# Contracting the path product of a graph layer over 128 rows instead of 64

**Profile.** How to read it: one execution, slowest core, us unless ns; L and a number is a source line. 1 busy time by engine, 2 the same in 40 slices (tenths; PEclk the granted TensorE clock), 3 DMA queues, 4 the chain that set the end, 5 groups by cost and what they waited for, 6 DMA issues and landing times. The chain is left out here.

```text
span 10771.5 us, 295622 instructions
## 1 busy us (share of the span) xinstructions
PE 9736.8 (90%) x73830; PEld 8438.2 (78%) x73831; DVE 7150.4 (66%) x20458; ACT 4613.9 (43%) x11021; POOL 4048.2 (38%) x3959
## 2 busy tenths in 40 slices
PE   5399999999788888989998999798886999999999
PEld 4298888888677778968888999688775997777776
DVE  9577777777687888995557999666555663333333
ACT  0076666767566661042225666433554222222222
POOL 0077777777444441007770000000774003333332
PEclk9999999999899999999999999799999995555555
DMA  9966666666699998837886666488776662111122
GB/s 401 391 220 228 225 224 227 229 228 227 206 351 347 352 349 268 276 99 268 281 276 189 184 184 167 148 288 279 208 207 114 195 205 67 52 52 52 52 52 59
DMA packets 1688006, 2268.63 MB, mean 211 GB/s; under 512 B 400299, under 2 KB 1156947, under 8 KB 1675155
## 3 DMA queue, kind: packets, MB, share of 16 engines
q1 hardware_dynamic: 1444498, 1592.13, 45.9%
q0 software_dynamic: 243456, 675.91, 19.2%
HBM read 1014.07 MB, written 1253.25 MB: 210 GB/s over the span
## 5 line engine op out<-in xcount | busy, mean ns | idle before, releaser
L834 POOL DMA_INDIRECT edges_by_dst<-x_nodes,o_index x1664 | 1746.9, 1050 | 561.3 <-issue 393.5
L1951 ACT ACTIVATE d_onehot<-d_onehot_bf 128x512 f32<-128x512 bf16 x1136 | 756.8, 666 | 1797.2 <-PE d_sum_ps L1975 1410.1
L1897 POOL DMA_INDIRECT node_table<-h_by_src,d_index x568 | 544.1, 958 | 2018.0 <-DVE d_index L1908 1838.1
L1975 PEld LDWEIGHTS d_sum_ps<-d_onehot,d_value 128*128 128x128 f32 x4544 | 1010.6, 327 | 368.6 <-issue 364.7
L1897 POOL DMA_INDIRECT node_table<-g_by_src,d_index x568 | 568.4, 1001 | 1799.3 <-DVE d_value L1925 1176.1
L1159 DVE TENSOR_TENSOR segment_sums<-segment_sums,d_sum_ps 128x128 f32 (+1 forms) x1136 | 323.1, 284 | 1361.6 <-PE d_sum_ps L1975 1014.8
L1975 PE MATMUL d_sum_ps<-d_onehot,d_value 128*128 128x128 f32 x4544 | 1177.6, 441 | 0.0
L1582 POOL DMA_INDIRECT hidden_by_src<-segment_sums,c_index x568 | 588.2, 1036 | 970.4 <-DVE segment_sums L1530 782.8
L745 PE MATMUL o_look_ps<-node_table,o_onehot_t 98*128 98x196 f32 x3328 | 786.7, 361 | 31.5 <-DVE segment_sums L635 26.0
L1285 PE MATMUL a_own_ps<-node_table,segment_sums 128*128 x4544 | 649.6, 286 | 181.4 <-ACT segment_sums L1312 124.7
L1324 POOL DMA_INDIRECT messages_by_src<-segment_sums,a_index x568 | 559.9, 986 | 635.3 <-DVE segment_sums L1256 422.7
(11 more groups left out here) (227 smaller groups left out, 22656.4 us busy)
## 6 DMA issues: line engine op xcount, KB each, us to landing
a_rows_in<-edges_by_dst SPq DMA_DIRECT2D x568, 360.0 KB
edges_by_dst<-node_table SPq DMA_DIRECT2D x99, 2048.0 KB, 47.4
b_rows_in<-messages_by_src SPq DMA_DIRECT2D x568, 258.0 KB
messages_by_src<-node_table SPq DMA_DIRECT2D x416, 352.0 KB
e_hidden<-hidden_by_src SPq DMA_DIRECT2D x568, 256.0 KB
h_by_src<-f_out SPq DMA_DIRECT2D x568, 256.0 KB
hidden_by_src<-node_table SPq DMA_DIRECT2D x416, 349.5 KB
f_places<-sloc_rows SPq DMA_DIRECT2D x284, 256.0 KB, 3.9
```

Source lines behind the costliest of these rows:

```text
L834: pool.indirect_dma_start(m.by_a, bass.IndirectOffsetOnAxis(ap=index[:, k, j:j + 1], axis=0), rows[:, k, j, 0:SENT], None).then_inc(sent.s ...
L1897: pool.indirect_dma_start(other[:, k, :, :].rearrange("p g c -> p (g c)"), None, source, bass.IndirectOffsetOnAxis(ap=index[:, k, :], axis ...
L1951: act.activation(oh[:, k % 2, :, :], oh_bf[:, k % 2, :, :].rearrange("p n g -> p g n"), ACT.Copy).then_inc(widened.sem, 1)
L1975: last = pe.matmul(sum_ps[k % SLOTS][:, 0:P], value[:, b, j:j + F // columns, :].rearrange("p g f -> p (g f)"), oh[:, b, j, :], start=j == ...
```

**Timings so far.**

- time, median of 3: 10,731.4 us
- the profiled execution: its own time, its span: 10,773.28 us, 10,771.5 us
- granted TensorE clock, mean: 0.897
- PE busy: 9,736.8 us (90%)
- DVE, ACT, POOL busy: 7,150.4, 4,613.9, 4,048.2 us

**Reference program.**

```python
def _L3_gnn_ref(x, sh, coeff, src, dst, ki, kj, ko):      # 64 paths, 16 harmonics an edge
    xg = x[src]
    vals = coeff[None, :] * xg[:, ki] * sh[:, kj]
    msg = jnp.zeros((sh.shape[0], D_OUT)).at[:, ko].add(vals)
    return jnp.zeros((x.shape[0], D_OUT)).at[dst].add(msg)
...
h = jnp.maximum(_layernorm(x, axis=-1), 0.0)
x = x + _L3_gnn_ref(h, edge_attr_16, L3_gnn_coeff, src, dst, ...)
```

**Patch.** The path product contracts 128 rows. `pick_sh` has 128 rows; those from 64 on match no path and are zero. `sh_t` has 128 partitions; a memset ahead of the loop sets the upper 64 of all 8 slots to zero, and the loads go on filling the lower 64.

```diff
-    m.pick_sh = sb("pick_sh", [K * NS, K, NPATH])
+    m.pick_sh = sb("pick_sh", [P, K, NPATH])
...
-        kj = ctx.enter_context(nc.sbuf_tensor("kj", [K * NS, NPATH], I32))
+        kj = ctx.enter_context(nc.sbuf_tensor("kj", [P, NPATH], I32))
...
-                v.scalar_tensor_tensor(m.pick_sh[:, j, :], kj_f[:, :], sh_place[0:K * NS, j:j + 1], coeff[:, :],
+                v.scalar_tensor_tensor(m.pick_sh[:, j, :], kj_f[:, :], sh_place[:, j:j + 1], coeff[:, :],
                                        ALU.is_equal, ALU.mult)
...
-        sh_t = sb(f"d_sh_t_{layer}", [K * NS, DEEP, P])
+        sh_t = sb(f"d_sh_t_{layer}", [P, DEEP, P])
...
-                    sp.dma_start(sh_t[:, k, :], m.sh_t.rearrange("(g c) e -> c g e", c=K * NS)[:, bass.ds(q, 1), :]
+                    sp.dma_start(sh_t[0:K * NS, k, :], m.sh_t.rearrange("(g c) e -> c g e", c=K * NS)[:, bass.ds(q, 1), :]
                                  .rearrange("c g e -> c (g e)")).then_inc(row_in.sems[k], 16)
...
             if weighted:
+                v.memset(sh_t[K * NS:P, :, :], 0.0)
                 v.memset(value[:, :, G:, :], 0.0).then_inc(padded, 1)
```

More of the change, by code:

```diff
@@ L275, in load_constants @@
         ki = ctx.enter_context(nc.sbuf_tensor("ki", [F, NPATH], I32))
-        kj = ctx.enter_context(nc.sbuf_tensor("kj", [K * NS, NPATH], I32))
+        kj = ctx.enter_context(nc.sbuf_tensor("kj", [P, NPATH], I32))
         ko = ctx.enter_context(nc.sbuf_tensor("ko", [NPATH, 1], I32))
         ki_f = ctx.enter_context(nc.sbuf_tensor("ki_f", [F, NPATH], F32))
-        kj_f = ctx.enter_context(nc.sbuf_tensor("kj_f", [K * NS, NPATH], F32))
+        kj_f = ctx.enter_context(nc.sbuf_tensor("kj_f", [P, NPATH], F32))
         ko_f = ctx.enter_context(nc.sbuf_tensor("ko_f", [NPATH, 1], F32))
@@ L283, in load_constants @@
         sh_place = ctx.enter_context(nc.sbuf_tensor("sh_place", [P, K], F32))
-        coeff = ctx.enter_context(nc.sbuf_tensor("coeff", [K * NS, NPATH], F32))
+        coeff = ctx.enter_context(nc.sbuf_tensor("coeff", [P, NPATH], F32))
         b_f2 = ctx.enter_context(nc.sbuf_tensor("b_f2", [P, F], F32))
@@ L301, in load_constants @@
             (m.w2[:, :], w["w2"]), (m.b2[:, :], rows(w["b2"], P)),
-            (ki[:, :], rows(w["ki"], F)), (kj[:, :], rows(w["kj"], K * NS)),
-            (ko[:, :], w["ko"].rearrange("(n a) -> n a", a=1)), (coeff[:, :], rows(w["coeff"], K * NS)),
+            (ki[:, :], rows(w["ki"], F)), (kj[:, :], rows(w["kj"], P)),
+            (ko[:, :], w["ko"].rearrange("(n a) -> n a", a=1)), (coeff[:, :], rows(w["coeff"], P)),
         ]
```

**Effect.** Change in run time: -9.3%.

The changed kernel took 9,726.77 us (median of 4 runs, 9,725.26 to 9,736.16), the kernel before on the same chip 10,730.4 us: a ratio of 0.9066, 95% interval 0.905 to 0.9082. The profiled execution spans 9,723.5 us at a mean granted clock of 0.978; before it was 0.897.

What follows compares the result with a forecast made beforehand. TensorE was taken to bound the last sum by destination; at the higher clock 3.15 us a group becomes 1.65, so 568 x 1.50 = 850 us saved gives 9,880 us, range 9,820 to 10,736.

Steps and rivals of the forecast that it cites:

- the prediction's main step: Last sum by destination: the clock decides, and full rows likelier than not lift the loop to 2.4 GHz; chance of faster 0.61.
- the clock stayed at 0.50 in the update: Last update, fully busy on 64 rows: cited as staying at 0.50, beside the 128-row projection on its way to 1.0.
- The row that the prediction set against its own step: Layer 1's update: 128 rows, busy 19.16 of 20 us, yet at 0.50; cited against full rows lifting the clock.
- The argument from full rows: Path product fills half the array's rows; the 128-row projection's clock was rising (0.81), so filling them likely lifts the loop's.
- the period at the high clock: Last sum's loop: 3.15 us a group becomes at best 1.58, taken as 1.65 for weight-load waits; 850 us saved.
- The way to a slower time: Path's full-height weights may stop loading beside running matmuls: up to 0.5 us a group, 284 us, about 11,015 us; chance 0.04.
- Small terms: In the loop POOL's 1,001 ns a gather and VectorE's 1.12 us a group lie below 1.58; the update may gain a little.

**Why the prediction was right in its direction and too small in its gain.**

**The main cause is TensorE's clock in the last layer's sum.** Before, the loop was entered after an idle stretch at a granted clock of 0.50, 1.2 GHz, and stayed there for 1,787 us, though TensorE was busy 200.00 of 200 us. With the rows filled, the same loop was entered at 0.50, left it within about 6 us of the first path product, and ran at 1.00, 2.4 GHz. That the clock decides, and that full rows were likelier than not to lift it, was the prediction's main step, and it held. The kernel before with nothing added but 19.59 us of full-row products ahead of the loop, so that it entered at 1.00, took 9,947.7 us in one run against 10,753.4: the clock alone, with 64 rows, is worth some 806 us with the cost of those products in it.

**It is the rows, and not the gap, that raise the clock.** The rival that the runs had to exclude: 64 rows also left a gap in TensorE's work, as the sum's 128-row weights didn't load beside the path product (0.65 us of waiting each group, and 0.23 us more ahead of the path's loads), and closing it could have raised the clock. With 128 rows and a wait that put the gap ahead of the sum's loads back, 0.95 and 0.85 us at the low clock, the clock rose all the same, and the kernel took 9,916.6 us. A group there took 3.05 us at the low clock against 3.15, so that the 0.10 us had a part in it is not excluded. The update of the nodes fits: products of 64 rows without such gaps, busy 10.00 of 10 us, and the clock fell from 1.00 to 0.50 in them, before and after the change. The prediction had it that the clock stayed at 0.50 in the update; it was entered at 1.00 in the kernel before too, as the clock rose in the 16 full-row sum products behind the last path product. A 64-row loop without the gap was not tried.

Full rows alone don't raise the clock everywhere. The row that the prediction set against its own step still stands: layer 1's update, all on 128 rows and busy 19.16 of 20 us, stayed at 0.50. There 62 matmul instructions of 128 columns passed in 20 us, where the last layer's projection at the same clock passed 15 in the 3 us before its clock rose. Why it stayed was not tested. The argument from full rows could not tell this loop from that stretch, so that it came out here is in part luck.

The Trainium skill's page "TensorE: Matmul & The Clock Gate", section "What's actually happening", has it that "the default state is throttled, and activity releases the throttle". The trace agrees for full rows in this loop (0.50, 0.84, 1.00 in three stretches of 3 us); busy time as the profile counts it, 200.00 of 200 us, didn't do it with 64 rows.

**The step that failed is the period at the high clock.** The prediction took half of the 3.15 us, 1.58, as the best that could be, and 1.65 as likely, since some of the weight loads' wait might not halve; this gave 850 us saved and 9,880 us, in a range from 9,820. The measured period is 1.351 us, and the time, 9,726.8 us, lies below that: 1,003.6 us were saved. Halving everything also halved a wait that the change removes: with 64 rows the first weight load of the sum came 0.65 us after the path's last (0.33 us at the high clock), with 128 rows it starts 0.33 us before the path product ends. That wait belonged to the 64 rows themselves. At the high clock a group takes 1.709 us with 64 rows and 1.351 with 128: 0.36 us, or 203 us over 568 groups. The wait isn't all of it: a wait of 0.46 us put back at 128 rows cost 0.30 us a group, and the path's two instructions took 0.70 us with 64 rows and 0.60 with 128. The 1.65 us would have been nearly right for 64 rows at the high clock; for 128 rows it left the overlap of the weight loads out.

**The way to a slower time ran in the wrong direction.** It supposed that weights of full height might stop loading beside running matmuls, at up to 0.5 us a group. In the kernel before the sum's own 128-row weights already loaded beside its 128-row products, eight loads in 1.78 us under 2.08 us of products. With the rows filled the path's loads did so as well, the first of them 0.26 us before the sum's products end, and so did the sum's first load beside the path product. The Trainium skill's page "TensorE: Matmul & The Clock Gate", section "Packing small matmuls — row/col tiling", lists that a weight load overlaps a running matmul only when its row group differs, though it also has a load into the background weight buffer pulled ahead. Here the 128-row weights loaded beside a 128-row product, in the same rows, and beside one of 96 rows, but not ahead beside one of 64. The measurement decides against the first of the two.

**Small terms.** POOL and VectorE stayed below the bound as forecast: of 200 us POOL is busy 140.86 and VectorE 163.45. Near the end of the loop 62 groups take 100 us at a DMA share of 0.85, with waits for gathered rows. The update gained nothing by starting at the higher clock: it started there before as well, and took 41 us both times.

**What to carry to other kernels.**

Read the granted clock beside the busy share: a TensorE that is busy 200 of 200 us at 0.50 has half its speed left, and a busy share alone can't show that. Where a loop at the low clock has a product on 64 rows, try zero rows that cost no columns (96 sufficed here), and look also at whether the next product's weights load ahead; a short run of full-row products before the loop is another way, and here it brought 806 of some 1,000 us in one run. Full rows were no guarantee: layer 1's update has them and stayed at 0.50. When forecasting a change of clock, take the waits inside the period one by one, since a change of shape can remove one of them altogether.

**What the runs showed that was not expected.**

- The clock that the 64-row loop keeps depends on how it is entered: it stayed at 0.50 for 1,787 us when entered there, and at 1.00 for nearly 1,000 us when entered there after 19.59 us of full-row products. The update, of 64-row products alone, was entered at 1.00 and fell to 0.50 within 4 us.
- A 128-row weight load doesn't run ahead beside a 64-row product (0.65 us of waiting at 0.50, 0.33 at 1.00), and does beside one of 96 or 128 rows (0.37 and 0.33 us before that product's end).
- The added rows cost the matmul nothing: at the high clock the path's two instructions took 0.70 us together with 64 rows and 0.60 us with 96 and with 128, though the median of one was 376 ns with 64 and 382 with the others.
